# Attention operands in another order: scores and the first four heads' product first, the rest beside and behind the softmax factors

## The chip, the cores and the metric

The kernel runs on one core of one Trainium2 chip. The metric is the device time of one execution in microseconds; the kernel before has a median of 1142.3 us over 3 runs. Lower is better.

## The reference, cut to what matters

A graph attention layer over 2048 nodes of width 512 with 16 heads of width 32, followed by a feed-forward layer with routed experts, each added to its input. Only the first part of the attention layer bears on the change:

```python
xn = layernorm(x)                                    # 2048 x 512
seq = (xn @ W_seq).reshape(N, H, DH)                 # the product
score1 = einsum('nhd,d->hn', seq, a1)
score2 = einsum('nhd,d->hn', seq, a2)
scores = leaky_relu(score1[:, :, None] + score2[:, None, :], 0.2)
scores = scores + (1.0 - adj)[None] * -65500.0       # the mask
attn = softmax(scores, axis=-1)
hidden = einsum('hij,jhd->ihd', attn, seq)
x = x + elu(hidden.reshape(N, 512) @ W_out + b_out)
...                                                  # expert layer
```

## The kernel before, in words

Nodes are handled in 16 tiles of 128 rows. The kernel is written by hand, engine by engine: each of the five queues (SP for DMAs, POOL, PE, ACT, DVE) runs its instructions in the written order and waits on semaphores. Line numbers here are those of the kernel before.

**Attention operands** (`attention_operands`, L142 to L519, a block of its own that all engines leave together). SP loads `w_seq_t`, `a_rep`, `x` in four parts of four tiles and `w_seq` (L216 to L223). POOL builds a diagonal of `a1` and `a2` (L242 to L253), then waits for the third part of `x` and issues 16 DMAs that read the adjacency matrix and write it as 8-bit floats, `mask` (L255 to L257). PE first multiplies `w_seq_t` by the diagonal, so that the scores become a product of `xn` with a 32-column matrix `v` (L268). Every f16 operand is split into a high and a low part, and a product is three matmuls for each of four 128-row chunks, 12 in all.

For each tile: DVE normalizes (`norm`, L431), ACT rounds to the high part (`high`, L361), DVE subtracts for the low part (`low`, L437), PE transposes both parts (`turn`, 8 transposes, L284), ACT copies them out of PSUM (`copy_turned`, L366), PE multiplies by `w_seq` (`product`, 12 matmuls of 512 columns into `p_seq`, L293) and by `v` (12 matmuls of 32 columns into `p_s`, L293). ACT saves the product as `seq` (`save`, L371), DVE the scores as `a_all` and `b_all` (L443, L445). Mean and variance come from DVE in groups of 4, 4 and 8 tiles (`moments`, L410 to L417). From tile 8 on each PE step has more in it: `turn_scores` transposes two earlier tiles' scores (L315), and for tiles 8 to 11 `degree` (16 matmuls of 512 columns, L306) counts the neighbours of 512 nodes. `fill_empty` on DVE (L458, L461) then sets the mask's column of nodes without neighbours. The first `degree` waits for all 16 mask DMAs.

After tile 15 come the **softmax factors**: the maximum over the `b` scores (L505, POOL's all-reduce L259), five elementwise steps on DVE (L510 to L518), four exponentials on ACT (L398 to L401). SP writes the score rows to DRAM and reads the first two heads' rows back, broadcast to all partitions, as `a_row` (L226, L230). The block ends there.

**Heads** (`attention_heads`). For each head h DVE makes the operand `g` from `seq` and the factors (`operand`, L679 and L682, then `low_part`, L687 and L689, with ACT's rounding `high_part` L617 between), and 16 blocks of the attention matrix are compared with the score row: 10 or 11 by ACT (`over`, L653), the others by DVE (`own`, L755). DVE ands each with the mask (`pick`, L772 and L777). PE multiplies `pick` and `mask` by `g` (L849, L852): first the first 8 blocks into `acc_first`, then the same blocks into `acc_later`, then the last 8 blocks into both. ACT's and DVE's splits of `w_out`, the bias and the routing weights (`split_out`, L639 to L643, L751) stand in head 0.

## Time and profile before

| | us |
|---|---|
| median of 3 runs | 1142.3 (1140.52 to 1146.06) |
| the profiled execution, own time | 1146.57 |
| its span | 1144.8 |
| operands: from the start to DVE's first operation of the heads | 110.09 |
| first `pick` on DVE | 114.84 |
| first matmul of the heads on PE | 115.68 |
| last of the heads' transposing DMA starts | 496.4 |
| mean granted TensorE clock | 0.977 |

Over the whole span PE is busy 92%, DVE 74%, ACT 62% and POOL 12%. All starts are microseconds from the start of the span. In a timeline a row merges neighbouring instructions of one form; its second number is how long they took together, the bracket is the idle time before it with what ended it. Matmuls overlap: from one start to the next start is the time that a step takes on PE.

### The profile page before, as it was taken

Reading aid. Unit: us, or ns where it says so; the run is one execution under the profiler, and the core shown is the slowest. Engines: PE = TensorE matmul, PEld = TensorE weight load, DVE = VectorE, ACT = ScalarE, POOL = GpSimd, SP = SyncE. Lnnn points to the kernel's source line nnn. Section 1 sums busy time; section 2 is a strip of 40 time slices with the busy share of each in tenths; the row PEclk is TensorE's granted clock in tenths of the full one; section 3 lists DMA queues with packets and bytes.
Section 4 is the critical chain, followed back from the end, with each engine's and each line's share of the span. In section 5 each row is a group of like instructions: output and inputs, shape, how many; then the busy total and the mean of one; then the engine's idle time right before and its main releaser. Section 6 shows DMA issues by size and latency. Waiting matters only on the chain.

```text
span 1144.8 us, 31527 instructions
## 1 busy us (share of the span) xinstructions
PE 1057.1 (92%) x13144; PEld 807.9 (71%) x13144; DVE 850.2 (74%) x1472; ACT 709.3 (62%) x754; POOL 139.5 (12%) x179
## 2 busy tenths in 40 slices
PE   5886899999999999997889999999999999998997
PEld 4443899999999999963466766565656665655775
DVE  5544999999999999966878756666666666663564
ACT  3524999999999999945533045665655656653100
POOL 4000000000000000010100112212221222211640
PEclk9988899999999999998989999999999999998999
DMA  9912112132131113138672237776766767677751
GB/s 251 106 11 94 54 56 76 40 76 76 40 73 43 56 60 76 40 66 242 147 229 75 73 121 219 223 234 216 236 226 229 236 222 238 220 218 236 217 177 38
DMA packets 97869, 159.28 MB, mean 139 GB/s; under 512 B 38720, under 2 KB 38720, under 8 KB 95680
## 3 DMA queue, kind: packets, MB, share of 16 engines
q1 hardware_dynamic: 89520, 133.88, 36.7%
q0 software_dynamic: 8224, 23.60, 10.1%
q8 instruction: 95, 1.56, 0.6%
q14 instruction: 30, 0.25, 0.1%
HBM read 140.55 MB, written 21.10 MB: 141 GB/s over the span
## 4 chain that ended last, share of the span: by engine, by line
PE 54%; DVE 14%; ACT 14%; issue 5%; DMA 2%; SPq 0%; DVEq 0%; ACTq 0%
PE p_gate_up L1379 19%; ACT over L653 9%; PE p_expert_gate_up L1379 9%; PE p_down L1403 8%; PE p_expert_down L1379 5%; PE acc_later L849 5%; PE acc_later L852 3%; DVE own L755 3%; DVE pick L772 2%; PE p_y L964 2%; PE acc_first L849 1%; DVE pick L777 1%; PE p_x_turned L1413 1%; DMA xn_rows<-rows 1%; ACT gu L1499 1%
## 5 line engine op out<-in xcount | busy, mean ns | idle before, releaser
L653 ACT ACTIVATE over<-a_row,neg_b 128x2048 int8<-128x2048 f32 x172 | 331.8, 1997 | 0.0
L1379 PE MATMUL p_gate_up<-x_parts,w_shared_parts 128*128 128x256 f16 (+1 forms) x2112 | 249.5, 276 | 2.3 <-issue 2.2
L1379 PEld LDWEIGHTS p_gate_up<-x_parts,w_shared_parts 128*128 128x128 f16 x2112 | 207.4, 99 | 41.1 <-issue 3.0
L849 PE MATMUL acc_later<-g,pick 128*128 128x132 f16 x2560 | 234.5, 221 | 1.4 <-DVE pick L772 1.4
L852 PE MATMUL acc_later<-g,mask 128*128 128x66 f16 x2560 | 234.1, 196 | 0.0
L849 PEld LDWEIGHTS acc_later<-g,pick 128*128 128x128 fp8e4 x2560 | 232.2, 98 | 1.6 <-DVE pick L772 1.6
L852 PEld LDWEIGHTS acc_later<-g,mask 128*128 128x128 fp8e4 x2560 | 232.2, 98 | 0.0
L849 PE MATMUL acc_first<-g,pick 128*128 128x132 f16 x1536 | 147.5, 223 | 16.6 <-DVE pick L772 15.5
L849 PEld LDWEIGHTS acc_first<-g,pick 128*128 128x128 fp8e4 x1536 | 141.8, 100 | 19.8 <-issue 12.4
L1537 ACT ACTIVATE silu<-p_gate_up 128x256 f32<-128x256 f32 x88 | 33.9, 385 | 185.3 <-PE p_gate_up L1379 185.3
L852 PE MATMUL acc_first<-g,mask 128*128 128x66 f16 x1536 | 146.6, 198 | 0.0
L852 PEld LDWEIGHTS acc_first<-g,mask 128*128 128x128 fp8e4 x1536 | 141.4, 99 | 0.0
L1403 PE MATMUL p_down<-w_shared_parts,a_parts 128*128 128x512 f16 x528 | 128.4, 379 | 4.0 <-DVE a_parts L1680 4.0
L772 DVE TENSOR_TENSOR pick<-over,mask 128x512 int32<-128x512 int32 x172 | 117.4, 690 | 10.2 <-ACT over L653 9.8
L1379 PE MATMUL p_expert_gate_up<-gu,xg_t 128*128 128x512 f16 x480 | 110.1, 379 | 1.1 <-ACT xg_t L1504 1.1
L755 DVE TENSOR_SCALAR own<-a_row,neg_b 128x2048 uint8<-128x2048 f32 x84 | 107.8, 1283 | 0.0
L1653 DVE SCALAR_TENSOR_TENSOR gu<-w_raw,gu 128x1024 f16<-128x1024 f32 x82 | 97.5, 1219 | 0.0
L1676 DVE TENSOR_TENSOR a_parts<-silu,p_gate_up 128x256 f16<-128x256 f32 x88 | 37.0, 421 | 76.8 <-ACT silu L1537 76.4
L1707 DVE SCALAR_TENSOR_TENSOR dn<-w_raw,dn 128x1024 f16<-128x1024 f32 x40 | 49.0, 1225 | 59.8 <-ACT dn L1532 59.8
L1403 PEld LDWEIGHTS p_down<-w_shared_parts,a_parts 128*128 128x128 f16 x528 | 50.7, 98 | 56.0 <-DVE a_parts L1680 6.0
L1379 PEld LDWEIGHTS p_expert_gate_up<-gu,xg_t 128*128 128x128 f16 x480 | 46.9, 98 | 55.1 <-ACT xg_t L1504 1.3
L1499 ACT ACTIVATE gu<-w_raw 128x1024 f16<-128x1024 f32 x82 | 83.0, 1048 | 0.0
(204 smaller groups left out, 1351.5 us busy)
## 6 DMA issues: line engine op xcount, KB each, us to landing
w_raw<-in_w_gate_up SPq DMA_DIRECT2D x43, 1024.0 KB, 6.0
w_raw<-in_w_down SPq DMA_DIRECT2D x42, 512.0 KB, 4.7
a_row<-a_rows SPq DMA_DIRECT2D x16, 1024.0 KB, 4.7
y_rows<-y_out SPq DMA_DIRECT2D x40, 256.0 KB, 5.9
w_raw<-in_w_shared SPq DMA_DIRECT2D x11, 768.0 KB, 5.5
x<-in_x SPq DMA_DIRECT2D x8, 1024.0 KB, 7.7
mask<-in_adj_t POOLq DMA_DIRECT2D x16, 256.0 KB, 20.8
xn_rows<-rows SPq DMA_DIRECT2D x16, 256.0 KB, 2.8
```

The costliest lines, as they stand in the source:

```text
L653: act.activation(over[o % OVER][:], a_row[h % 2][:], ACT.Sign, scale=-1.0, bias=keep["neg_b"][:, h * T + j:h * T + j + 1]).then_inc(over_r ...
L755: dve.tensor_scalar(own[at % OWN][:], a_row[h % 2][:], keep["neg_b"][:, h * T + j:h * T + j + 1], float(TRUE), ALU.is_gt, ALU.mult).then_i ...
L772: dve.tensor_tensor(pick[j % RING][:].bitcast(I32), over[n % OVER][:].bitcast(I32), mask_words[:, j, :], ALU.bitwise_and).then_inc(over_us ...
L849: of_pick = pe.matmul(out, pick[j % RING][:, t * P:(t + 1) * P].bitcast(F8), operands[:, j, 0:2 * GW], start=(j == 0 and r == 0), stop=Fal ...
L852: of_mask = pe.matmul(out.rearrange("p (s c) -> p s c", s=2)[:, :, DH + 1:GW], mask[:, j, t * P:(t + 1) * P], operands[:, j, 2 * GW:3 * GW ...
L1379: mm = pe.matmul(out_ap, lhs(a, c), rhs(b, c), start=(n == 0), stop=(n == 3 * count - 1))
L1403: mm = pe.matmul(p_dn[m][:], a_parts[q][:, a, m * P:(m + 1) * P], w_sh[b][:, f, 2, :], start=(f == 0 and n == 0), stop=(f == FC - 1 and n ...
L1499: act.activation(gu16[:, 0, cs, :], gu_raw[q][:, cs, :], ACT.Copy, scale=WS).then_inc(gu_high, 1)
L1537: act.activation(silu[f % 2][:], p_gu[f % 2][:, 0:BLK], ACT.Silu, scale=1.0 / WS)\
L1653: dve.scalar_tensor_tensor(flat(gu16[:, 1, cs, :]), flat(gu_raw[q][:, cs, :]), WS, flat(gu16[:, 0, cs, :]), ALU.mult, ALU.subtract).then_i ...
L1676: dve.tensor_tensor(a_parts[q][:, 0, :], silu[q][:], up, ALU.mult).then_inc(a_high_ready, 1)
L1707: dve.scalar_tensor_tensor(flat(dn16[:, 1, :, :]), flat(dn_raw[k % 2]), WS, flat(dn16[:, 0, :, :]), ALU.mult, ALU.subtract).then_inc(dn_lo ...
```

## The change

The 16 tiles go through PE with a narrower product. `v` (32 columns) and the 128 columns of `w_seq` that belong to heads 0 to 3 stand side by side in `w_seq_parts`; `score(t)` is 12 matmuls of 160 columns into `p_a`. The other 384 columns are `finish(t)`, 12 matmuls into `p_b`: 7 of them stand behind `score` of tiles 3, 5, 7, 9, 11, 13 and 15, five more behind the last tile, then come the four `degree` blocks without a break, and the last four `finish` behind these. The transposed tile is written in place of its `x` tile instead of into a ring of two. Scores are transposed four tiles at a time. `operand(0)` needs only scores, factors and heads 0 to 3's product; DVE runs it and `low_part(0)`, then all four `fill_empty`, and then starts head 0. ACT saves `finish` 9 to 11 behind the exponentials, 12 to 15 behind the first four `over` of head 0. `split_out` moves from head 0 to head 1, since `wo` lies where `w_seq_parts` was. Statistics come in groups of four tiles, a tile at a time. On SP `a_rep` and the first part of `x` are issued ahead of `w_seq_t`; POOL sets `pass_row` after the diagonal. New waits: PE needs all 16 `finish` saved (`seq_saved`) before the first write of `acc_later`; SP needs 8 `finish` made before it loads `w_out`; DVE needs `seq_saved` for head 4. The two blocks of the program are one, and the two-tile loops are written out.

```diff
-DEGREE_AT = T // 2
-GROUPS = [(0, 4), (4, 8), (8, 16)]
+STATS_GROUP = 4
+SPREAD_AT, INVERT_AT, ROOT_AT = [3, 7], [4, 8], [3, 7]
+ROWS_GROUP, ROWS_LAG = 4, 1
+FINISH_AFTER = [3, 5, 7, 9, 11, 13, 15]
+SAVED_BEFORE, FINISH_LATE = 9, 12
...
+    xn_t = x_all[:].bitcast(F16).rearrange("p t (r c m) -> p t r c m", r=2, c=KC)
...
+        sp.dma_start(a_rep[:], io["a_rep"]).then_inc(a_in, 16)
+        load_x(0)
+        sp.dma_start(w_seq_t[:], io["w_seq_t"].rearrange("(c p) k -> p c k", p=P)).then_inc(wt_in, 16)
+        sp.dma_start(w_seq[:], io["w_seq"].rearrange("(c p) k -> p c k", p=P)).then_inc(w_in, 16)
+        for r in range(1, 4):
+            load_x(r)
+
+        sp.wait_ge(rows_saved, T // ROWS_GROUP)
+        sp.dma_start(dram["a_rows"], s_t).then_inc(rows_out, 16)
+        sp.wait_ge(rows_out, 16)
+        for q in range(2):
+            sp.dma_start(keep["a_row"][q][:], dram["a_rows"][q:q + 1, :].broadcast_to([P, N]))\
...
+        def score(t):
+
+            pe.wait_ge(xn_t_ready, t + 1)
+            wait_from(pe, seq0_saved, t - 1)
+            wait_from(pe, scores_saved, t - 1)
+            product(p_a[t % 2][:, 0:2 * H + P], t, (0, 2 * H + P)).then_inc(scored, 1)
+
+        def finish(t):
+
+            if t == 0:
+                pe.wait_ge(w_low, 2)
+            wait_from(pe, seq_saved, t - 1)
+            product(p_b[t % 2][:, 0:D - P], t, (2 * H + P, 2 * H + D)).then_inc(finished, 1)
...
-
-
-                pe.wait_ge(scores_saved, max(DEGREE_AT + pair, 2 * pair + 2))
-                for q in range(2):
-                    tr = pe.transpose(p_s[(pair + 1) % 2][0:H, (q + 1) * P:(q + 2) * P], a_all[:, :, 2 * pair + q], ident[:])
-                tr.then_inc(rows_turned, 1)
...
-                    product(p_seq[q][:], xs, lambda r, c: w_parts[r][:, c, :])
-                    if isinstance(t, int) and t > DEGREE_AT:
-
-                        pe.wait_ge(rows_saved, t - DEGREE_AT)
-                    product(p_s[q][:, 0:2 * H], xs, lambda r, c: v_parts[r][:, c, :]).then_inc(projected, 1)
-                    if isinstance(t, int) and 0 <= t - DEGREE_AT < T // 2 - 1:
-                        turn_scores(t - DEGREE_AT)
-                    if isinstance(t, int) and 0 <= t - DEGREE_AT < N // 512:
-                        degree(t - DEGREE_AT)
...
+        for t in range(T):
+            if t + 1 < T:
+                turn(t + 1)
+            score(t)
+            if t in FINISH_AFTER:
+                finish(FINISH_AFTER.index(t))
+            if t >= ROWS_GROUP and t % ROWS_GROUP == ROWS_LAG:
+                turn_scores(t // ROWS_GROUP - 1)
+        for t in range(len(FINISH_AFTER), FINISH_LATE):
+            finish(t)
+            if t == len(FINISH_AFTER):
+                turn_scores(T // ROWS_GROUP - 1)
+        for b in range(N // 512):
+            degree(b)
+        for t in range(FINISH_LATE, T):
+            finish(t)
+
+    def save_rest(act, t):
+        act.wait_ge(finished, t + 1)
+        act.activation(keep["seq"][:, 1:KC, t, :], p_b[t % 2][:, 0:D - P].rearrange("p (c d) -> p c d", c=KC - 1),
+                       ACT.Copy, scale=1.0 / WS).then_inc(seq_saved, 1)
...
+        def save(t):
+            act.wait_ge(scored, t + 1)
+            act.activation(keep["seq"][:, 0, t, :], p_a[t % 2][:, 2 * H:2 * H + P], ACT.Copy, scale=1.0 / WS)\
+               .then_inc(seq0_saved, 1)
...
+        act.wait_ge(factors_in, 1)
+        act.activation(keep["e_pos"][:], ea[:], ACT.Exp).then_inc(exps_ready, 1)
+        act.activation(keep["e_neg"][:], eb[:], ACT.Exp).then_inc(exps_ready, 1)
+        act.activation(keep["fac"][:, :, 0], z[:].rearrange("p h t -> p (h t)"), ACT.Exp).then_inc(exps_ready, 1)
+        act.activation(keep["fac"][:, :, 1], m[:].rearrange("p h t -> p (h t)"), ACT.Exp).then_inc(exps_ready, 1)
+        for t in range(SAVED_BEFORE, FINISH_LATE):
+            save_rest(act, t)
...
+        def save_scores(t):
+
+            dve.wait_ge(seq0_saved, t + 1)
+            dve.tensor_scalar(ab_all[:, :, :, t].rearrange("p w h -> p (w h)"), p_a[t % 2][:, 0:2 * H],
+                              1.0 / WS, None, ALU.mult).then_inc(scores_saved, 1)
...
+        for t in range(T):
+            if t + 3 < T:
+                norm(t + 3)
+            if t + 2 * STATS_GROUP < T:
+                moments(t + 2 * STATS_GROUP)
+            if t + 2 < T:
+                low(t + 2)
+            if t >= 1:
+                save_scores(t - 1)
+            if t in SPREAD_AT:
+                spread(2 + SPREAD_AT.index(t))
+            if t in INVERT_AT:
+                invert(2 + INVERT_AT.index(t))
+            if t > ROWS_GROUP and t % ROWS_GROUP == ROWS_LAG + 1:
+                save_rows(t // ROWS_GROUP - 1)
+        save_scores(T - 1)
...
+        save_rows(T // ROWS_GROUP - 1)
+        dve.wait_ge(max_all, 1)
...
+    def fill_empty(dve, b):
+
+        cols = slice(b * 512, (b + 1) * 512)
+        words = slice(b * 128, (b + 1) * 128)
+        dve.wait_ge(counted, b + 1)
...
+        sp.wait_ge(keep["seq_made"], T // 2)
         sp.dma_start(keep["w_out_raw"][:], io["w_out"].rearrange("(c p) k -> p c k", p=P)).then_inc(w_in, 16)
...
-                if n == HIGH_AT and h == 0:
+                if h == 0 and n < T - FINISH_LATE:
+                    save_rest(act, FINISH_LATE + n)
+                if n == HIGH_AT and h == 1:
                     split_out()
...
+            if h == 0:
+                dve.wait_ge(keep["exps_ready"], 2)
+                dve.wait_ge(keep["seq0_saved"], T)
+                dve.wait_ge(keep["seq_made"], T // 2)
+            if h == PER_GROUP:
+                dve.wait_ge(keep["seq_saved"], T)
...
-        dve.memset(acc_later[:, LATER_BANKS - 1, 2 * GW:PER_BANK * 2 * GW], 0.0).then_inc(folded, 1)
         operand(0)
         low_part(0)
+        dve.wait_ge(keep["exps_ready"], 4)
+        for b in range(N // 512):
+            fill_empty(dve, b)
```

**PE, tile 8 before.** The instructions of one tile: 8 transposes, the product, the scores, two f32 transposes of scores, a degree block, and the next tile's transposes.

```order
L284 MATMUL p_xt<-ident,xn_parts 128x128 x8
L293 MATMUL p_seq<-w_seq_part,xn_t 128x512 x12
L293 MATMUL p_s<-v_part,xn_t 128x32 x12
L315 MATMUL p_s<-ident,a_all 16x128 x2
L306 MATMUL p_w<-mask,ones 128x512 x16
L284 MATMUL p_xt<-ident,xn_parts 128x128 x8
L293 MATMUL p_seq<-w_seq_part,xn_t 128x512 x12
L293 MATMUL p_s<-v_part,xn_t 128x32 x12
L315 MATMUL p_s<-ident,a_all 16x128 x2
L306 MATMUL p_w<-mask,ones 128x512 x16
```

The change cuts this row of 12 and its neighbour of 12 apart in another way.

**PE, tiles 2 to 5 of the change.** `p_a` is the 160-column product, `p_b` the 384-column one.

```order
L254 MATMUL p_xt<-ident,xn_parts 128x128 x8
L263 MATMUL p_a<-w_seq_part,x 128x160 x12
L254 MATMUL p_xt<-ident,xn_parts 128x128 x8
L263 MATMUL p_a<-w_seq_part,x 128x160 x12
L263 MATMUL p_b<-w_seq_part,x 128x384 x12
L254 MATMUL p_xt<-ident,xn_parts 128x128 x8
L263 MATMUL p_a<-w_seq_part,x 128x160 x12
L254 MATMUL p_xt<-ident,xn_parts 128x128 x8
L263 MATMUL p_a<-w_seq_part,x 128x160 x12
L263 MATMUL p_b<-w_seq_part,x 128x384 x12
L287 MATMUL p_w<-ident,ab_all 16x128 x4
```

The 512- and 32-column products became one of 160; every second tile has one of 384 behind it.

**PE, from the last tile to the heads, in the change.**

```order
L254 MATMUL p_xt<-ident,xn_parts 128x128 x8
L263 MATMUL p_a<-w_seq_part,x 128x160 x24
L263 MATMUL p_b<-w_seq_part,x 128x384 x24
L287 MATMUL p_w<-ident,ab_all 16x128 x4
L263 MATMUL p_b<-w_seq_part,x 128x384 x48
L300 MATMUL p_w<-mask,ones 128x512 x64
L263 MATMUL p_b<-w_seq_part,x 128x384 x48
```

The degree blocks, between tiles before, follow 12 of the 16 wide products; four more stand between them and the first head's matmuls.

**ACT, from the exponentials' end to head 0's seventh comparison, before.**

```order
L617 ACTIVATE g<-g 128x16x66 [waits weighted]
L653 ACTIVATE over<-a_row,neg_b 128x2048 [waits rows_in0]
L653 ACTIVATE over<-a_row,neg_b 128x2048 x6
L617 ACTIVATE g<-g 128x16x66 [waits weighted]
L639 ACTIVATE wo<-w_out_raw 128x2048 [waits w_out_in]
L641 ACTIVATE bias<-b_raw 128x512 [waits b_out_in]
L643 ACTIVATE wr<-wr_raw 128x68 [waits w_route_in]
L653 ACTIVATE over<-a_row,neg_b 128x2048
```

Seven comparisons follow each other, and the splits for the output projection follow the second head's rounding.

**ACT, the same place in the change.**

```order
L335 ACTIVATE seq<-p_b 128x3x128 [waits seq_made] x3
L621 ACTIVATE g<-g 128x16x66 [waits weighted]
L657 ACTIVATE over<-a_row,neg_b 128x2048 [waits rows_in0]
L335 ACTIVATE seq<-p_b 128x3x128 [waits seq_made]
L657 ACTIVATE over<-a_row,neg_b 128x2048
L335 ACTIVATE seq<-p_b 128x3x128 [waits seq_made]
L657 ACTIVATE over<-a_row,neg_b 128x2048
L335 ACTIVATE seq<-p_b 128x3x128 [waits seq_made]
L657 ACTIVATE over<-a_row,neg_b 128x2048
L335 ACTIVATE seq<-p_b 128x3x128 [waits seq_made]
L657 ACTIVATE over<-a_row,neg_b 128x2048 x3
L621 ACTIVATE g<-g 128x16x66 [waits weighted]
L657 ACTIVATE over<-a_row,neg_b 128x2048
```

The save of a wide product (`seq<-p_b`) stands behind each of the first four comparisons and waits for PE; the three splits are gone from this head.

**DVE, from the last factors to the first pick, in the change** (before, the mask's `empty` and `mask` rows stand among the tiles 8 to 12).

```order
L699 TENSOR_TENSOR g<-g 128x16x66 [waits high_ready]
L701 TENSOR_SCALAR g<-g 128x16x66 [waits low_ready]
L513 TENSOR_SCALAR empty<-p_w 128x512 [waits counted,exps_ready]
L516 TENSOR_TENSOR mask<-mask,empty 128x16x128 [waits degree_read]
L513 TENSOR_SCALAR empty<-p_w 128x512 [waits counted]
L516 TENSOR_TENSOR mask<-mask,empty 128x16x128 [waits degree_read]
L513 TENSOR_SCALAR empty<-p_w 128x512 [waits counted]
L516 TENSOR_TENSOR mask<-mask,empty 128x16x128 [waits degree_read]
L513 TENSOR_SCALAR empty<-p_w 128x512 [waits counted]
L516 TENSOR_TENSOR mask<-mask,empty 128x16x128 [waits degree_read]
L775 MEMSET acc_later 128x264 [waits mask_filled]
L787 TENSOR_TENSOR pick<-over,mask 128x512 [waits over_ready,rows_in0]
L767 TENSOR_SCALAR own<-a_row,neg_b 128x2048
```

All four fills of the mask now stand between head 0's operand and its first pick.

## Rows read from the trace of the kernel before

**Rows 1.** Timeline of PE, one tile with its degree block: start us, us, operation, idle before.

```profile
61.82 6.37 PE L306 MATMUL p_w<-mask,ones 128*128 128x512 fp8e4 x16 [6.22 <-DMA mask<-in_adj_t]
68.03 0.61 PE L284 MATMUL p_xt<-ident,xn_parts 128*128 128x128 f16 x8
68.47 2.75 PE L293 MATMUL p_seq<-w_seq_part,xn_t 128*128 128x512 f16 x12
71.06 0.45 PE L293 MATMUL p_s<-v_part,xn_t 128*128 128x32 f16 x12
71.37 0.38 PE L315 MATMUL p_s<-ident,a_all 128*16 128x128 f32 x2
71.58 3.61 PE L306 MATMUL p_w<-mask,ones 128*128 128x512 fp8e4 x16
75.04 0.61 PE L284 MATMUL p_xt<-ident,xn_parts 128*128 128x128 f16 x8
```

**Rows 2.** Timeline of PE: first product, a stall, first head.

```profile
21.26 3.64 PE L293 MATMUL p_seq<-w_seq_part,xn_t 128*128 128x512 f16 x12 [0.19 <-ACT xn_t L366]
24.73 0.45 PE L293 MATMUL p_s<-v_part,xn_t 128*128 128x32 f16 x12
...
35.06 0.62 PE L284 MATMUL p_xt<-ident,xn_parts 128*128 128x128 f16 x8 [3.20 <-DVE xn_parts L437]
...
115.68 0.27 PE L849 MATMUL acc_first<-g,pick 128*128 128x132 f16 x1 [12.16 <-DVE pick L772]
```

**Rows 3.** Windows: us of window, busy us (count) of PE to POOL, clock, DMA share, GB/s.

```profile
60.00:70.00 10.00, 8.18 (x32) 3.44 (x33) 1.74 (x2) 1.25 (x2) 0.00 (x0) 0.66 0.03 4
...
120.00:124.00 4.00, 3.73 (x43) 3.29 (x40) 4.00 (x5) 4.00 (x3) 0.00 (x0) 0.50 0.00 0
```

**Rows 4.** Timeline of DVE, from the first statistics to the first pick.

```profile
9.80 2.47 DVE L410 BATCH_NORM_STATS2 stats<-x 128x6 f32<-128x512 f32 x4 [9.80 <-DMA x<-in_x]
...
16.42 2.29 DVE L472 SCALAR_TENSOR_TENSOR w_seq_part<-w_seq,w_seq_part 128x2048 f16<-128x2048 f32 x1 [1.11 <-ACT w_seq_part L346]
...
22.36 2.47 DVE L410 BATCH_NORM_STATS2 stats<-x 128x6 f32<-128x512 f32 x4
...
68.23 0.69 DVE L458 TENSOR_SCALAR empty<-p_w 128x512 uint8<-128x512 f32 x1 [12.18 <-PE p_w L306]
...
71.16 0.54 DVE L431 TENSOR_SCALAR xn_stage<-x,mv,rstd 128x512 f32<-128x512 f32 x1
71.62 0.69 DVE L437 TENSOR_TENSOR xn_parts<-xn_stage,xn_parts 128x512 f16<-128x512 f32 x1
...
104.85 0.43 DVE L510 TENSOR_TENSOR z<-a_all,b_top 128x256 f32<-128x256 f32 x1 [0.36 <-POOL b_top L259]
...
110.09 0.28 DVE L758 MEMSET acc_later<- 128x264 f32 x1 [2.32 <-PEq L144]
...
114.84 0.69 DVE L772 TENSOR_TENSOR pick<-over,mask 128x512 int32<-128x512 int32 x1 [0.22 <-ACT over L653]
...
124.02 0.69 DVE L777 TENSOR_TENSOR pick<-own,mask 128x512 int32<-128x512 int32 x1
```

**Rows 5.** Timeline of POOL: issue of the mask's 16 DMAs.

```profile
18.21 8.93 POOL L257 DMA_DIRECT2D mask<-in_adj_t  x16 [9.09 <-DMA x<-in_x]
```

**Rows 6.** Timeline of ACT: one tile's copies, and the first head.

```profile
68.75 1.02 ACT L366 ACTIVATE xn_t<-p_xt 128x1024 f16<-128x1024 f16 x1 [14.19 <-PE p_xt L284]
69.67 0.62 ACT L361 ACTIVATE xn_parts<-xn_stage 128x512 f16<-128x512 f32 x1
70.19 0.59 ACT L371 ACTIVATE seq<-p_seq 128x512 f32 x1
...
112.74 13.35 ACT L653 ACTIVATE over<-a_row,neg_b 128x2048 int8<-128x2048 f32 x7
...
126.97 1.89 ACT L639 ACTIVATE wo<-w_out_raw 128x2048 f16<-128x2048 f32 x1
```

**Rows 7.** The page's part 5, the head stage's accumulating product on PE.

```profile
L849 PE MATMUL acc_later<-g,pick 128*128 128x132 f16 x2560 | 234.5, 221 | 1.4 <-DVE pick L772 1.4
```

More of the change, by code:

```diff
@@ L105, in peeled_both @@
     body(count - 1, False, True)
-def rolled(eng, first, last, count, body):
-    for i in range(first):
-        body(i)
-    with eng.Fori(first, last) as i:
-        body(i)
-    for i in range(last, count):
-        body(i)
-def tile_there(t):
-    return not isinstance(t, int) or 0 <= t < T
 def wait_from(eng, sem, value):
@@ L519, in _, with attention_heads @@
             dve.wait_ge(mask_filled, N // 512)
-def attention_heads(nc, ctx, sem, io, dram, keep):
+    return sync, gpsimd, tensor, scalar, vector, save_rest, fill_empty
+def attention_heads(nc, ctx, sem, io, dram, keep, save_rest, fill_empty):
     sb, ps, _ = make_tools(nc, ctx)
@@ L779, in vector @@
                     m += 1
-                if h == 0 and j == LOW_AT + 1:
+                if h == 1 and j == LOW_AT + 1:
                     split_out(0, keep["wo"][:, 1], keep["w_out_raw"][:], keep["wo"][:, 0])
@@ L879, in tensor @@
                 weigh(h, j, firsts)
+            if h == 0:
+                pe.wait_ge(keep["seq_saved"], T)
+                pe.wait_ge(folded, 1)
             wait_from(pe, later_read, h)
@@ L1784, in program @@
                 keep["w_seq_t"] = fsb("w_seq_t", [P, KC, D], F32)
-                keep["w_seq_parts"] = [fsb(f"w_seq_part{r}", [P, KC, D], F16) for r in range(2)]
             keep["over"] = [esb(f"over{r}", [P, N], I8) for r in range(OVER)]
@@ L1790, in program @@
             keep["heads_t"] = esb("heads_t", [P, H // PER_GROUP, T, 2, P], F16)
+            with ExitStack() as first:
+                fsb, _, _ = make_tools(nc, first)
+                keep["w_seq_parts"] = [fsb(f"w_seq_part{r}", [P, KC, 2 * H + D], F16) for r in range(2)]
             keep["wo"] = esb("wo", [P, 2, KC, D], F16)
@@ L1794, in program @@
         keep["w_sh"] = [w_all[:, :, r] for r in range(2)]
+        keep["seq0_saved"], keep["seq_made"], keep["seq_saved"] = sem("seq0_saved"), sem("seq_made"), sem("seq_saved")
+        keep["exps_ready"] = sem("exps_ready")
         keep["rows_in"] = [sem(f"rows_in{q}") for q in range(2)]
@@ L1811, in program @@
             keep["g"] = [asb(f"g{q}", [P, T, G_COLS], F16) for q in range(2)]
-            attention_operands(nc, io, dram, keep, ident)
-            heads = attention_heads(nc, during, sem, io, dram, keep)
+            with ExitStack() as only:
+                operands = attention_operands(nc, only, sem, io, dram, keep, ident)
+            heads = attention_heads(nc, during, sem, io, dram, keep, *operands[5:])
         with ExitStack() as late:
@@ L1836, in _ @@
         def _(sp):
+            operands[0](sp)
             heads[0](sp)
@@ L1846, in _ @@
         def _(pe):
+            operands[2](pe)
             heads[3](pe)
@@ L1852, in _ @@
         def _(act):
+            operands[3](act)
             heads[1](act)
@@ L1858, in _ @@
         def _(dve):
+            operands[4](dve)
             heads[2](dve)
```

569 lines of the change are left out of this document (261 added, 308 removed).

## The prediction

> **What bounds the kernel now.** I read PE's timeline first, one tile with its degree block [rows 1]. From start to start a tile costs PE 0.44 us of transposes, 2.59 of product, 0.31 of scores and 0.21 for two turned score tiles, and a degree block 3.46 (71.58 to 75.04). PE runs without a gap there, so in tiles 8 to 15 its own work sets the pace. Then I looked for what stands between such stretches. Ahead of the first degree block PE waits 6.22 us for the mask [rows 1], 3.20 us at tile 3 for DVE, which works through eight tiles' statistics, and 12.16 us between the last score and the first head [rows 2], while DVE, POOL, ACT and SP make factors and score rows. After such a wait PE is also slow: in the window 60 to 70 us the granted clock is 0.66, in 120 to 124 it is 0.50, which is 1.2 of 2.4 GHz [rows 3]. The degree block behind the mask took 6.21 us (61.82 to 68.03) instead of 3.46.
>
> DVE's timeline gives the other end [rows 4]: the factors begin at 104.85, the heads at 110.09 and the first `pick` comes at 114.84. From there PE, ACT and DVE are all nearly full for 380 us; I take that stage as fixed, so the answer is how much earlier the first picks come. All positions are in the profiled execution (1146.57 us), which is 4.3 above the median of 1142.3; I subtract the shift from the median.
>
> **Step 1, the start.** Between the first part of `x` at 9.80 [rows 4] and its third at 18.21, where POOL issues the mask [rows 5], three megabyte transfers land (`w_seq`, two parts of `x`): 2.8 us each. The swap on SP brings the first part to about 7.0 and `w_seq_t` to 9.8; the second part stays at about 15.4, the mask's issue at 18.2 too. DVE now wants the second part early: statistics 2.47 us for four tiles, about 0.6 for mean and variance, `low(1)` 0.69, the inverse 0.2, `norm(2)` 0.46 (71.16 to 71.62), the split of `v` 0.3: 20.1. Then ACT's larger weight split must be there (three quarters of about 1.9, behind two copies of 0.92 and 0.52 [rows 6]), about 21.7, DVE's counterpart is three quarters of 2.29 [rows 4], 1.7, and `norm(3)`, one tile's statistics and `low(2)` are 0.46 + 0.62 + 0.69. So PE turns tile 2 at about 25.2. `pass_row` on POOL moves two short operations ahead of a wait that lasts until 18.2: nothing.
>
> **Step 2, PE's work from there to the last degree block.** A matmul of 512 columns takes 2.59/12 = 0.216 us, one of 32 takes 0.31/12 = 0.026. By columns, 160 are 0.068 and 384 are 0.162; on the straight line between both rows they are 0.076 and 0.165. I take 0.82 us for `score` and 1.95 for `finish`, near the former, as the 32-column row is the odd one. The Trainium skill (TensorE: Matmul & The Clock Gate, back-to-back issue gap) gives for real weight-load and matmul streams about 81 ns at 128 columns and 131 at 512; by an estimate from it a `score` costs 0.2 us more and a `finish` 0.6 less, the sum some 4 us less. The rows disagree at both ends (8 transposes of 128 columns in 0.44 are 55 ns, 512 columns 216), and the measurement decides.
> Still to do: 14 turns x 0.44 = 6.2; 15 scores x 0.82 = 12.3; 12 finishes x 1.95 = 23.4; 16 turned score tiles = 1.7; 4 degree blocks x 3.46 = 13.8. Together 57.4.
>
> **Step 3, what PE will wait.** For tiles 3 and 4 it waits for `low` on DVE, whose step with statistics is about 1.8 us plus ACT's save in front of `save_scores`: tile 4 turns at 29.5, where PE's own work would be at 27.7: 1.8. PE starts slow, as now (the first product took 3.47 instead of 2.59 [rows 2]): 0.9. Two groups of mean, variance and inverse, 0.8 each, of which half is hidden: 0.9. In steady state two tiles cost PE 2 x 1.26 + 1.95 = 4.47, ACT 2 x (0.92 + 0.52) [rows 6] plus saves of about 0.9 = 3.8, DVE 3.7. So PE sets the pace, and the last degree block ends at 25.2 + 57.4 + 3.6 = **86.2**. The first needs the mask only at 72.4; it lands at 61.8 [rows 1]. That 6.22 us wait is gone, with 10 us to spare.
>
> **Step 4, from there to the picks.** DVE fills the last quarter of the mask (68.23 to 71.16, 2.93), clears a bank (0.2) and picks at **89.5**: 25.3 earlier than 114.84. Its other work is covered: the last score is at about 60.5, score rows are turned and copied by 66, factors end near 69, exponentials near 70, `operand(0)` and `low_part(0)` by 76, when the first degree block ends. SP's row DMAs have until 88 as well; the end of the block with its barrier (2.32 us of idle DVE [rows 4]) goes in the same cover.
> ACT has the new wait: behind its first comparison it waits for `finish(12)`, 86.2 + 1.95. Four comparisons of 1.91 [rows 6] and four saves of 0.42 bring the fifth to 97.6; before it was ready at 112.74 + 5 x 1.91 = 122.3: 24.7 earlier. DVE would take it at about 98. The six comparisons queued behind wait with it; nobody needs them before.
> PE makes four finishes first and reaches head 0 at 94.0, only 21.7 earlier than 115.68. But for the first eight blocks it needs their picks; the eighth was made at 124.02 to 124.71 [rows 4], so now at about 99.6, and PE has only 42 pairs of matmuls at 0.092 [rows 7] = 3.9 us to do until then. Without that cover it would cost up to 3.6. The wait for `seq_saved` (about 95) ends earlier still. `split_out` (1.89 us and two short ones of ACT [rows 6]) moves one head on: work conserved, some 0.3 us either way.
> **Sum:** 25.3 by DVE, 24.7 by ACT, taken as 25.0. As a check by gaps: mask wait 6.2, the slow degree block 2.7, stall 3.2, 11.3 from the last turned scores (12.16 before 115.68) to the pick, 7.8 of finishes moved behind, 2.1 by narrower matmuls: 33.3 gained; last fill 3.1, waits of step 3 3.6, less done by 25.2 1.9: 24.7 left. On the profiled execution 1121.6, on the median **1117.3 us**.
>
> **Rivals.**
> *PE never waits.* Step 3 vanishes because DVE's and ACT's queues keep ahead: 3.6 more, **1113.7**. Against: `low(4)` stands behind a save that waits for PE.
> *The queues pace the tiles.* Turning tile t+1, its copy 0.92, `high` 0.52, a save 0.3, `save_scores` 0.2, `norm` 0.46, statistics 0.62, `low` 0.69 and the turn 0.44 follow one another for each two tiles: 4.15 us without handovers, of eight. At 0.15 each it is 5.3 instead of 4.47, over seven pairs, with the wider matmuls of the straight line (15 x 0.1 + 12 x 0.03 = 1.9): 7.7 later, **1125.0**. For it speaks that this is nearly PE's own pace; against it that the statistics end at tile 7.
> *PE stays at 1.2 GHz (slower).* The first half is cut into 0.82 us products with waits. If the clock stayed at 0.50 as in 120 to 124 until the degree blocks, the 43.6 us of work ahead of them would double: 43.6 later instead of 25 earlier, **1160.9**. It decides from 25/43.6 = 57% of that work at the low clock. For it: that window had PE busy 3.73 of 4.00 us and the clock was still low. Against it: tiles 5 on leave PE hardly any gap, and in rows 1 PE was back at full pace after 6 us of unbroken matmuls. The Trainium skill (same page, Part 1) says that the clock is low by default and that sustained activity releases it; the row of 0.50 agrees for sparse work.
> *The mask arrives no earlier than it must.* If its DMAs, in the same bandwidth as before, landed 10 us later there would be nothing to lose yet; the whole gain goes only with 35 us more, or if the long head stage absorbs the shift: **1141**. Nothing in the rows asks for either; I leave it for the case that the stage before the heads is not what sets the end.
>
> **How the numbers follow.** Forecast 0.62 (1115 to 1121 on its own, from 0.5 us either way in each step), PE without waits 0.12, paced by the queues 0.18, 1.2 GHz 0.04, nothing gained 0.04. The low end is the never-waiting case with 2 us for the saved idle time around the moved splits and an earlier `x`; the high end the paced case with 1.5 us more. That gives 1111.5 to 1126.5, which leaves out the last two cases and the tails, some 0.15. A measurement of this kernel tells 0.5% (5.7 us) from no change; all cases but the last two are beyond it: faster 0.92, same 0.04, slower 0.04.
>
> **What would show it.** In the profile after: the first 384-column product ends near 33; pairs of tiles take about 4.5 us on PE; no wait for the mask; degree blocks back to back, 13.8 us, ending near 86; granted clock 1.00 from 35 to 94; first pick at 89 to 90, ACT idle about 13 us before its second comparison, the last heads' DMA at about 471 instead of 496.4. I am wrong if the tiles take over 5 us a pair, if the fills of the mask or the first heads wait for something else, or if the head stage takes longer than 382 us between first pick and that DMA.

## The result, and the profile after

The changed kernel takes 1126.23 us (median of 4 runs, 1124.96 to 1127.09) beside 1142.88 for the kernel before (4 runs, 1140.52 to 1146.06): ratio 0.9857, 95% interval 0.9834 to 0.9879. That is 16.7 us faster where 25.0 were forecast; the time lies above the 1115 to 1121 us that the forecast itself allowed, and 0.3 us inside the upper end of its whole range. The profiled execution took 1125.56 us, with a span of 1123.8 and a mean granted clock of 0.988.

First the timeline of PE, with columns as in [rows 1]. The first row answers to step 1, the five from 39.10 are one pair of tiles, the others are the steps behind the tiles and answer to [rows 1, 2].

```profile
24.94 1.04 PE L254 MATMUL p_xt<-ident,xn_parts 128*128 128x128 f16 x8 [2.67 <-DVE xn_parts L433]
25.76 1.81 PE L263 MATMUL p_a<-w_seq_part,x 128*128 128x160 f16 x12
...
31.19 2.11 PE L263 MATMUL p_b<-w_seq_part,x 128*128 128x384 f16 x12
...
38.66 0.60 PE L287 MATMUL p_w<-ident,ab_all 128*16 128x128 f32 x4
39.10 0.61 PE L254 MATMUL p_xt<-ident,xn_parts 128*128 128x128 f16 x8
39.54 0.99 PE L263 MATMUL p_a<-w_seq_part,x 128*128 128x160 f16 x12
40.37 0.61 PE L254 MATMUL p_xt<-ident,xn_parts 128*128 128x128 f16 x8
41.84 0.99 PE L263 MATMUL p_a<-w_seq_part,x 128*128 128x160 f16 x12 [0.86 <-DVE ab_all L451]
42.67 2.11 PE L263 MATMUL p_b<-w_seq_part,x 128*128 128x384 f16 x12
44.62 0.61 PE L254 MATMUL p_xt<-ident,xn_parts 128*128 128x128 f16 x8
...
69.45 7.96 PE L263 MATMUL p_b<-w_seq_part,x 128*128 128x384 f16 x48
77.25 13.98 PE L300 MATMUL p_w<-mask,ones 128*128 128x512 fp8e4 x64
91.07 7.96 PE L263 MATMUL p_b<-w_seq_part,x 128*128 128x384 f16 x48
98.87 0.22 PE L864 MATMUL acc_first<-g,pick 128*128 128x132 f16 x1
```

The start is as forecast (24.94, forecast 25.2), and so are the products: `score` 0.83 us from start to start (39.54 to 40.37), `finish` 1.95 (42.67 to 44.62). The degree blocks run in one piece, 13.82 us, without a bracket: there is no wait for the mask. But they begin at 77.25 and end at 91.07, 4.9 us later than the forecast 86.2. The pair of tiles shows where that comes from: from turn to turn it takes 5.52 us (39.10 to 44.62), 5.96 where `turn_scores` stands in it, and before its second `score` PE waits 0.86 us for DVE's `ab_all`. This wait occurs six times: 0.83, four times 0.86, 0.79, together 5.06 us. The forecast had a pair of 4.47 us and no such wait.

To see who is late, ACT's timeline of the same pair and then DVE's.

```profile
39.74 1.02 ACT L362 ACTIVATE x<-p_xt 128x1024 f16<-128x1024 f16 x1 [2.27 <-PE p_xt L254]
40.66 0.62 ACT L358 ACTIVATE xn_parts<-xn_stage 128x512 f16<-128x512 f32 x1
41.18 0.27 ACT L367 ACTIVATE seq<-p_a 128x128 f32<-128x128 f32 x1
41.34 0.49 ACT L335 ACTIVATE seq<-p_b 128x384 f32<-128x384 f32 x1
41.71 1.03 ACT L362 ACTIVATE x<-p_xt 128x1024 f16<-128x1024 f16 x1
```

```profile
41.49 0.21 DVE L451 TENSOR_SCALAR ab_all<-p_a 128x32 f32<-128x32 f32 x1 [2.06 <-ACT seq L367]
```

Read them backwards. PE's `score` at 41.84 needs the other buffer of `p_a` free; DVE empties it at 41.49 (`save_scores`) and waits for ACT's `save` of the same tile (41.18). That `save` had been possible since about 36.7, when PE finished that `score` and began the wide product. In the 2.27 us before 39.74 ACT did nothing: its next instruction was the copy of the *next* turned tile, and PE turned that tile only after the wide product. So a 0.27 us save stood 4.5 us behind a copy and a rounding (0.92 + 0.52) that it had nothing to do with. The kernel makes DVE wait for ACT's `save` because both read one bank of PSUM; the Trainium skill (PSUM — Partial Sum Buffer, PSUM bank collisions raise a hardware error) says that two engines must not access one bank and quadrant at the same time, reads included. No run here took that wait away, so none shows it.

Behind the tiles, DVE's timeline answers to [rows 4], POOL's to [rows 5] and ACT's to [rows 6].

```profile
7.06 2.47 DVE L406 BATCH_NORM_STATS2 stats<-x 128x6 f32<-128x512 f32 x4 [7.06 <-DMA x<-in_x]
...
15.14 2.47 DVE L406 BATCH_NORM_STATS2 stats<-x 128x6 f32<-128x512 f32 x4 [1.36 <-DMA x<-in_x]
...
80.98 0.69 DVE L513 TENSOR_SCALAR empty<-p_w 128x512 uint8<-128x512 f32 x1 [0.28 <-PE p_w L300]
...
92.00 2.29 DVE L516 TENSOR_TENSOR mask<-mask,empty 128x2048 int32<-128x2048 int32 x1
94.42 0.28 DVE L775 MEMSET acc_later<- 128x264 f32 x1
94.60 0.67 DVE L787 TENSOR_TENSOR pick<-over,mask 128x512 int32<-128x512 int32 x1
```

```profile
18.48 9.03 POOL L241 DMA_DIRECT2D mask<-in_adj_t  x16 [13.14 <-DMA x<-in_x]
```

```profile
78.81 1.99 ACT L657 ACTIVATE over<-a_row,neg_b 128x2048 int8<-128x2048 f32 x1
93.22 0.49 ACT L335 ACTIVATE seq<-p_b 128x384 f32<-128x384 f32 x1 [12.41 <-PE p_b L263]
```

Loads, mask and fills lie where steps 1 and 4 put them, and everything from 91.07 on follows at the forecast distance: the pick comes 3.5 us behind the last degree block (forecast 3.3), at 94.60, which is 20.2 earlier than before. ACT's new wait, 12.41 us, costs PE almost nothing, as forecast: its short waits for picks in `acc_first` add up to 3.4 us, and before, without the 12.16 us ahead of head 0, to 4.1.

The page's part 5 answers to [rows 7], and the windows (columns as in [rows 3]) show the clock, first from the tiles to head 0, then in head 1.

```profile
L864 PE MATMUL acc_later<-g,pick 128*128 128x132 f16 x2560 | 236.0, 221 | 3.4 <-DVE pick L787 3.4
```

```profile
35.00:65.00 30.00, 24.95 (x276) 20.09 (x276) 15.54 (x42) 18.87 (x38) 0.00 (x0) 1.00 0.91 92
...
91.00:99.00 8.00, 8.00 (x53) 4.83 (x51) 7.57 (x12) 5.78 (x6) 0.00 (x0) 1.00 0.00 0
...
140.00:142.00 2.00, 0.22 (x5) 0.06 (x2) 2.00 (x4) 2.00 (x2) 0.00 (x0) 1.00 0.00 0
142.00:144.00 2.00, 0.34 (x7) 0.34 (x8) 2.00 (x3) 1.33 (x1) 0.00 (x0) 0.98 0.00 0
144.00:146.00 2.00, 2.00 (x28) 2.00 (x26) 2.00 (x5) 1.76 (x2) 0.00 (x0) 0.50 0.00 0
146.00:148.00 2.00, 2.00 (x33) 2.00 (x32) 2.00 (x4) 0.76 (x1) 0.00 (x0) 0.66 0.84 287
148.00:150.00 2.00, 2.00 (x49) 2.00 (x47) 2.00 (x6) 1.86 (x2) 0.00 (x0) 1.00 0.58 238
```

The wait of PE for a `pick` in `acc_later` has grown from 1.4 us to 3.4. It lies in head 1 (140.2 to 143.66), behind the moved `split_out`, and after it PE runs at 1.2 GHz: 28 matmuls in the 2 us from 144, where there are 49 from 148. From the first pick to the start of the heads' last transposing DMA it is 384.0 us (94.60 to 478.57) where it was 381.6 (114.84 to 496.42). The head stage, which the forecast took as fixed, gives back 2.4 us. DVE's timeline shows what stood ahead of the `pick` that PE waited for:

```profile
133.97 0.69 DVE L787 TENSOR_TENSOR pick<-over,mask 128x512 int32<-128x512 int32 x1 [3.36 <-ACT over L657]
...
137.64 2.28 DVE L763 SCALAR_TENSOR_TENSOR wo<-w_out_raw,wo 128x2048 f16<-128x2048 f32 x1
...
140.59 1.22 DVE L745 TENSOR_TENSOR sums<-sums,counts 128x1024 f32<-128x1024 f32 x1
...
142.92 0.68 DVE L787 TENSOR_TENSOR pick<-over,mask 128x512 int32<-128x512 int32 x1
```

First DVE waits 3.36 us for a comparison that ACT's three splits push back; then come DVE's own three splits, 2.95 us from 137.64 to 140.59.

### The profile page after: what moved, and what is told of

It is laid out like the page before. It is cut to its first block, busy times and chain, and to the rows that moved or that the text cites. A ratio compares the mean times of both kernels' runs of the same rounds, so it can differ in the third digit from the quotient of the medians.

```text
span 1123.8 us, 31417 instructions
## 1 busy us (share of the span) xinstructions
PE 1052.2 (94%) x13144; PEld 815.8 (73%) x13144; DVE 848.4 (75%) x1455; ACT 710.0 (63%) x768; POOL 139.7 (12%) x179
## 4 chain that ended last, share of the span: by engine, by line
PE 61%; DVE 16%; ACT 12%; issue 7%; DMA 3%; SPq 1%; DVEq 0%; ACTq 0%
PE p_gate_up L1397 19%; PE p_expert_gate_up L1397 9%; PE p_down L1421 8%; ACT over L657 7%; PE acc_later L864 5%; PE p_expert_down L1397 5%; PE acc_later L867 3%; DVE own L767 3%; DVE pick L787 3%; PE p_b L263 2%; PE p_y L982 2%; DVE pick L792 2%; PE acc_first L864 2%; PE p_w L300 1%; PE p_x_turned L1431 1%
## 5 line engine op out<-in xcount | busy, mean ns | idle before, releaser
L864 PE MATMUL acc_first<-g,pick 128*128 128x132 f16 x1536 | 144.0, 221 | 3.6 <-DVE pick L787 3.4
L864 PEld LDWEIGHTS acc_first<-g,pick 128*128 128x128 fp8e4 x1536 | 139.3, 98 | 6.0 <-DVE pick L787 5.1
L867 PE MATMUL acc_first<-g,mask 128*128 128x66 f16 x1536 | 143.1, 196 | 0.0
```

The costliest lines, as they stand in the source:

```text
L864: of_pick = pe.matmul(out, pick[j % RING][:, t * P:(t + 1) * P].bitcast(F8), operands[:, j, 0:2 * GW], start=(j == 0 and r == 0), stop=Fal ...
L867: of_mask = pe.matmul(out.rearrange("p (s c) -> p s c", s=2)[:, :, DH + 1:GW], mask[:, j, t * P:(t + 1) * P], operands[:, j, 2 * GW:3 * GW ...
```

## The experiments

Theory A: the 8.3 us that are missing are (1) the six waits behind ACT's order, about 5, (2) the head stage, about 2.4, most of it from `split_out` in head 1, and (3) a remainder of the size by which two profiled executions differ. Rivals: (B) the queues are full and any order would take as long; (C) the loss in the heads comes from the new start of head 0, not from `split_out`. Two more questions belong to the prediction: how much of the gain is the order of the degree blocks alone, and what the moved `finish` and the swapped loads are worth.

All times below are medians; the ratio is to runs of the kernel before on the same chip (1142.63 us for the first four, 1141.71 for the last four). "First pick" and "last DMA" (the heads' last transposing one) are starts in the profiled execution, us. Kernels whose head stage is alike agree in "between" within 0.06 us (the change, e1, e3, e8; before and e4; e2 and e5), so a difference of 1 us there is far from chance.

| kernel | time | ratio (95%) | first pick | last DMA | between |
|---|---|---|---|---|---|
| before | 1142.88 | 1 | 114.84 | 496.42 | 381.58 |
| the change | 1126.23 | 0.9857 (0.9834 to 0.9879) | 94.60 | 478.57 | 383.97 |
| e1_save_first | 1120.98 | 0.9807 (0.9791 to 0.9824) | 89.44 | 473.37 | 383.93 |
| e2_split_head0 | 1123.45 | 0.9836 (0.9813 to 0.9859) | 94.72 | 477.30 | 382.58 |
| e3_late_weights | 1122.88 | 0.9831 (0.9813 to 0.9849) | 91.86 | 475.81 | 383.95 |
| e4_before_degree_last | 1131.97 | 0.9905 (0.9890 to 0.9919) | 104.09 | 485.73 | 381.64 |
| e5_all_three | 1116.03 | 0.9762 (0.9745 to 0.9779) | 86.29 | 468.89 | 382.60 |
| e6_before_split1 | 1147.07 | 1.0039 (1.0025 to 1.0053) | 112.95 | 497.11 | 384.16 |
| e7_finish_ahead | 1135.02 | 0.9929 (0.9916 to 0.9943) | 102.33 | 487.25 | 384.92 |
| e8_weights_first | 1127.33 | 0.9872 (0.9857 to 0.9887) | 95.43 | 479.40 | 383.97 |

**e1_save_first**: the change, with ACT's save ahead of the next tile's copy and rounding.

```diff
         for t in range(T):
+            if t >= 1:
+                save(t - 1)
             if t + 1 < T:
                 copy_turned(t + 1)
             if t + 3 < T:
                 high(t + 3)
-            if t >= 1:
-                save(t - 1)
```

> The change with one edit: on ACT the save of scores (save(t-1)) stands ahead of copy_turned(t+1) and high(t+3). Theory A (the 0.86 us waits of PE ahead of every second score come from save_scores(t-2), which hangs on a save queued behind a copy that waits for the turn behind the wide product): the six waits go, a pair of tiles falls from 5.52-5.96 to 4.5-4.9 us, the last degree block ends near 86 instead of 91.1, first pick near 89.5, median about 1121.5 (4.5 to 5 us under the change). Rival B (PE would then wait for low or copy_turned instead, since turn, copy, high, save, low form the same ring): the waits only change their name, pair still above 5.3, median within 1.5 us of the change (1126).

PE's timeline of this kernel, one pair of tiles and the end:

```profile
38.45 0.61 PE L254 MATMUL p_xt<-ident,xn_parts 128*128 128x128 f16 x8
38.90 0.99 PE L263 MATMUL p_a<-w_seq_part,x 128*128 128x160 f16 x12
39.73 0.61 PE L254 MATMUL p_xt<-ident,xn_parts 128*128 128x128 f16 x8
40.18 1.00 PE L263 MATMUL p_a<-w_seq_part,x 128*128 128x160 f16 x12
41.02 2.11 PE L263 MATMUL p_b<-w_seq_part,x 128*128 128x384 f16 x12
42.97 0.61 PE L254 MATMUL p_xt<-ident,xn_parts 128*128 128x128 f16 x8
...
72.09 13.98 PE L300 MATMUL p_w<-mask,ones 128*128 128x512 fp8e4 x64
85.91 7.96 PE L263 MATMUL p_b<-w_seq_part,x 128*128 128x384 f16 x48
```

The brackets are gone in all pairs (one wait of 0.29 us is left, at the last tile), the pair takes 4.52 us (4.95 with `turn_scores`), the degree blocks end at 85.91 and the first pick is at 89.44. The forecast had 4.47, 86.2 and 89.5. One `save` moved ahead on one engine is worth 5.2 us, and B falls: the queues had room, only the order was wrong. The time interval of this kernel does not touch that of the change.

**e2_split_head0**: the change, with `split_out` in head 0 again, on ACT and DVE.

```diff
-                if n == HIGH_AT and h == 1:
+                if n == HIGH_AT and h == 0:
                     split_out()
...
-                if h == 1 and j == LOW_AT + 1:
+                if h == 0 and j == LOW_AT + 1:
```

> The change with the split of w_out, bias and routing weights back in head 0 (ACT at its seventh comparison, DVE behind low_part). Theory A (in head 1 the split lets PE idle 3.4 us, after which its clock is at 0.50 for some 4 us, against 1.4 us of idle at full clock in head 0 of the kernel before): the 3.4 us wait shrinks to about 1.5, no window of 0.50 behind it, median about 1124 (2 us under the change), last transposing DMA of the heads near 476.5 instead of 478.6. Rival B (ACT and DVE are full, so the split costs the same in any head): the wait moves to head 0 with the same length, median within 0.7 us of the change.

PE's longest wait is 2.30 us (before 119.41) and the head stage takes 382.58 us, 1.4 less than in the change. By time alone the intervals overlap; the positions in the trace carry the verdict. It returns a good half of the 2.4. Neither theory has it all: the wait shrinks, but to 2.30 us where A had 1.5, and the lower clock stays, 0.58 and 0.56 in the two windows from 120 on.

**e3_late_weights**: the change, with the split of the 384 wide columns of `w_seq` one tile later on ACT and two on DVE, so that the preparation of tile 2 isn't behind it. They are needed only at the first `finish`.

```diff
-        split_weights(1)
         for t in range(T):
...
+            if t == 0:
+                split_weights(1)
...
-        low_weights(1)
         for t in range(T):
...
+            if t == 1:
+                low_weights(1)
```

> The change with the split of the 384 wide columns of w_seq moved: on ACT behind high(3), on DVE behind low(3), out of the way of the third tile. Theory A (tile 2 turns at 24.9 because norm(3), statistics and low(2) stand behind 1.9 us of wait and 1.7 us of split on DVE): tile 2 turns near 21.5 to 22, but DVE's split then comes ahead of save_scores(0) and delays tile 4; PE's pace of 5.5 us a pair begins about 1.5 us earlier, first pick 93 instead of 94.6, median about 1124.7. Rival B (the start does not matter, the first wide product waits for the split anyway): first wide product still at 31, median 1126 within 0.7.

Tile 2 is turned at 22.02 instead of 24.94, the first wide product starts at 28.45 instead of 31.19, and 2.7 us of that reach the first pick (91.86). B falls; A had the direction, but expected the pick only at 93. Here too the time intervals overlap, and the positions carry the verdict.

**e4_before_degree_last**: the kernel before, with its four degree blocks behind the last tile and the fills behind the factors. Products keep their 512 columns.

```diff
-                    if isinstance(t, int) and 0 <= t - DEGREE_AT < N // 512:
-                        degree(t - DEGREE_AT)
...
             turn_scores(T // 2 - 1)
+            for b in range(N // 512):
+                degree(b)
...
-                    if isinstance(t, int) and 0 <= t - DEGREE_AT - 1 < N // 512:
-                        fill_empty(t - DEGREE_AT - 1)
...
+            for b in range(N // 512):
+                fill_empty(b)
```

> The kernel before with one edit: the four degree blocks behind the last tile on PE, the four fills of the mask behind the factors on DVE; products as before (512 + 32 columns), heads as before. Theory A (most of the gain is the mask's transfer and the softmax chain covered by other work, not the split of the product): the 6.2 us wait and the slow block go, tiles end near 81 instead of 103.5, the degree blocks cover the factors, fills end near 97.5, first pick near 102.5 instead of 114.8, median about 1130.5. Rival B (the gain needs the narrow products): first pick not before 108, median above 1136.

The wait for the mask is gone, the blocks take 13.98 us in one piece (81.69 on), and the first pick comes 10.7 us earlier than before (104.09, 1.6 later than A had it). By ratio that move saves 0.95% of the time where the change saves 1.43%, so more than half of the change's gain; it needs neither the narrower product nor the cut at head 4.

**e5_all_three**: the three diffs above in one kernel, e1, e2 and e3.

> The change with three edits together: ScalarE saves the scores of the tile before ahead of the copy of the turned tile, the last parts of the layer are split in head 0 again, and the wide part of w_seq is split later. Each alone moved the last head's transposing DMA from 478.57 to 473.37, 477.30 and 475.81, so 5.2, 1.3 and 2.8 us. Theory A (the three are different waits, one after the other): the gains add to 9.3, the DMA starts near 469.3, first pick near 87, time about 1117. Rival B (the early weights hide behind the same wait as the scores' copy, so two of them are one): DMA near 472, time about 1120. With A's start the first wide product ends near 30 and the pair of tiles stays at 4.5 to 4.9.

The first pick is at 86.29 and the last DMA at 468.89: 9.7 us earlier than in the change, where the three single gains add to 5.2 + 1.3 + 2.8 = 9.3. So they are three separate losses, as A had it, and rival B of this run falls. At 0.9762 it is the fastest kernel of the study: 25.7 us below the 1141.71 of the kernel before, and 10.2 below the change.

**e6_before_split1**: the kernel before, with nothing but `split_out` moved from head 0 to head 1 (the edit of e2, the other way round).

```diff
-                if n == HIGH_AT and h == 0:
+                if n == HIGH_AT and h == 1:
                     split_out()
...
-                if h == 0 and j == LOW_AT + 1:
+                if h == 1 and j == LOW_AT + 1:
```

> The kernel before with only the split of the last layer's parts moved from head 0 to head 1. Theory A (the split costs more in head 1, since by then the picks are no further ahead than the copies): a wait of TensorE near 3.4 us in head 1 in place of 1.4 in head 0, the clock down to its lower level behind it for some 4 us, and the time 1.4 to 2.5 us above the kernel before. Rival B (the cost belongs to the change's later first pick and the longer lists of picks, not to the place): no change within 0.7 us and a wait of 1.4.

Windows of head 1 in this kernel:

```profile
158.00:160.00 2.00, 0.61 (x14) 0.45 (x10) 2.00 (x4) 2.00 (x2) 0.00 (x0) 1.00 0.03 8
160.00:162.00 2.00, 0.00 (x0) 0.00 (x0) 2.00 (x4) 1.73 (x1) 0.00 (x0) 1.00 0.00 0
162.00:164.00 2.00, 1.82 (x29) 1.68 (x30) 2.00 (x4) 1.36 (x2) 0.00 (x0) 0.80 0.00 0
164.00:166.00 2.00, 2.00 (x27) 2.00 (x25) 2.00 (x3) 1.16 (x1) 0.00 (x0) 0.50 0.63 176
```

The same picture as in the change: a wait of 3.45 us before 162.06, then the lower clock. The head stage takes 384.16 us, 2.6 more than before, and the time is 0.39% higher (interval 0.25 to 0.53%), 2.9 to 6.1 us, more than the 1.4 to 2.5 that A expected. Behind the last DMA of the heads the two traces take the same (648.0 us and 648.4), so the traces show 2.6 us of it and no more. The move of `split_out` costs these 2.6 by itself, with the old start of the heads; C falls for it. This execution also says something of the base of the forecast: up to head 1 it runs the code of the kernel before, and its first pick is at 112.95, not 114.84. Its first degree block began 0.6 us earlier and took 5.08 us where [rows 1] has 6.37.

**e7_finish_ahead**: `FINISH_LATE` 16 for 12, so all wide products stand ahead of the degree blocks.

```diff
-SAVED_BEFORE, FINISH_LATE = 9, 12
+SAVED_BEFORE, FINISH_LATE = 9, 16
```

> The change with all sixteen wide products ahead of the degree blocks (FINISH_LATE 16 for 12), so nothing of the sequence product is left beside the softmax factors. Theory A (TensorE bounds the stage up to the degree): four products of 1.95 us come ahead of the degree, which ends near 98.9 in place of 91.07; the first pick comes 7.8 us later and the four products fill no idle time any more: time 1132 to 1134. Rival B (ScalarE and the queues bound it, so the products fit into waits): the pick 2 to 4 us later, time 1128 to 1130. Rival C: TensorE, idle from the degree's end, comes to the heads at 1.2 GHz for some us and loses 2 more: 1135.

The first pick is 7.7 us later (102.33), as four products of 1.95 ask. PE then has nothing to do until the picks, and the windows show the start of head 0:

```profile
98.00:103.00 5.00, 0.95 (x5) 0.22 (x3) 4.40 (x6) 1.89 (x1) 0.00 (x0) 0.98 0.00 0
103.00:107.00 4.00, 2.53 (x27) 2.13 (x28) 4.00 (x8) 0.80 (x1) 0.00 (x0) 0.50 0.00 0
107.00:111.00 4.00, 3.78 (x46) 3.57 (x45) 4.00 (x6) 4.00 (x4) 0.00 (x0) 0.50 0.00 0
```

After 4.19 us without work PE is at 1.2 GHz to beyond 111, where in the change it was at 1.00 throughout. The head stage is 0.95 us longer (384.92 to 383.97), half of what C of this run expected. The same edit takes the four saves out of ACT's head 0, so 0.95 is what is left of both. A is right on the pick, B falls. By ratio the four late `finish` are worth 0.72% of the time, 8.2 us.

**e8_weights_first**: the change with the loads on SP in their order before (`w_seq_t`, `a_rep`, `x0`).

```diff
+        sp.dma_start(w_seq_t[:], io["w_seq_t"].rearrange("(c p) k -> p c k", p=P)).then_inc(wt_in, 16)
         sp.dma_start(a_rep[:], io["a_rep"]).then_inc(a_in, 16)
         load_x(0)
-        sp.dma_start(w_seq_t[:], io["w_seq_t"].rearrange("(c p) k -> p c k", p=P)).then_inc(wt_in, 16)
```

> The change with the first loads in their order before: w_seq_t, then a_rep, then x0. By the traces x0's statistics start at 7.06 in place of 9.80 and w_seq_t comes 2.7 us later in the change. Theory A (the first wide product waits for the x0 chain and the split of the weights in turn, so the order of two loads shifts both by under a microsecond): within 0.7 us of the change. Rival B (the statistics of x0 set the start): 2 to 3 us slower than the change, the second tile turned near 27.5 in place of 24.94.

Statistics start at 9.29 instead of 7.06, the second part's at 15.76 instead of 15.14, tile 2 is turned at 25.55 instead of 24.94, the first pick is 0.8 us later. The times don't tell this kernel and the change apart; by position it is 0.8 us later at the pick and at the last DMA, just beyond the 0.7 of A and far from the 2 to 3 of B, which falls. Of the 2.2 us only 0.6 arrive at PE: in the change DVE idled 1.36 us for the second part of `x`, and that idle time takes up the rest, as DVE goes to the second part's statistics without a pause here.

## Why the prediction was wrong in size

Two of its own signs of being wrong came true: pairs of tiles over 5 us, and a head stage over 382 us.

**The start** held: `x0` at 7.06 (forecast 7.0), second part at 15.14 (15.4), mask at 18.48 (18.2), tile 2 at 24.94 (25.2). e3 shows that this was no floor: the forecast had named the larger weight split as what tile 2 waits for, and did not ask whether it had to stand there.

**PE's work** held: `score` 0.83 and `finish` 1.95 us where 0.82 and 1.95 were taken. That is 69 ns for 160 columns, 162 for 384 and, from 13.82/64, 216 for 512. The sustained figures that the prediction quoted from the Trainium skill (TensorE: Matmul & The Clock Gate, back-to-back issue gap; about 81 ns at 128 columns, 131 at 512) lie above the 69 ns of the 160 columns and below the 216 ns of the 512, so this trace does not agree with them.

**What PE will wait** is the step that failed, in its sentence on the steady state: "So PE sets the pace", with 4.47 us for a pair. It added up the work of each queue and compared the sums (PE 4.47, ACT 3.8, DVE 3.7). The sums were right, as e1 shows, but a queue that is 85% full can still be late: ACT idled 2.27 us at the head of the pair, held by an instruction that waited for PE, and did all its work after that. The real pace was 5.74 on average (39.10 to 62.06 over four pairs), and the six waits, 5.06 us, are nearly the whole difference: from tile 2's turn to the last degree block the forecast had 57.4 + 3.6 = 61.0 us, the change took 66.13, and e1 61.07. The rival *the queues pace the tiles* named the outcome (5.3 us a pair, 1125.0). Its chain was right up to `save_scores`, but it went on through `norm`, statistics and `low`, and these are not in it: a wait of PE ends on `ab_all` each time. It also had 1.9 us for wider matmuls that did not come, and nothing for the 2.1 us of the heads. So it came near the time by luck: two errors cancel.

The 3.6 us for the start were right as a sum and not in their parts. In e1 the waits behind tile 2's turn are nearly nil; the time is in slow matmuls instead (the `score` at 25.67 takes 1.60 us from start to start).

**From there to the picks** held: 3.5 us from the last block to the pick (3.3), no wait for the mask, ACT's second comparison harmless. The late `finish` paid as the forecast's gap sum had it (7.8 us; e7 7.7 at the pick).

**The head stage as fixed, `split_out` at 0.3 us either way**, is the second step that failed, by about 2 us. "Work conserved" was true of ACT's 1.89 us and false of the time, and DVE's half of the splits, 2.95 us, was not in the term at all. In head 1 of the change the three splits (129.40 to 131.87 on ACT, right behind the rounding of the next `g`) push a comparison back by 2.5 us; DVE waits 3.36 us for it, then makes its own splits, PE waits 3.44 for the pick behind them, and then PE's clock falls. In head 0 of the kernel before the same splits made DVE wait 2.55 and PE 1.41, and the clock stayed. What differs can be read from DVE's timeline: its wait is 0.8 us longer, and in head 1 an addition to `sums` (1.13 us, 140.59 to 141.72), which head 0 does not have, stands between the splits and the pick. Together that is 1.9 of the 2.0 us by which PE's wait grew; no run took ACT's part, DVE's part and the addition apart. e6 measures 2.6 us for this step and e2 gives back 1.4. What the remaining 1.0 us is (e2 and e5 382.6, before and e4 381.6) stays open. Two things in the traces bear on it. The wait of e2 is 0.9 us longer than that of the kernel before and the lower clock follows it. And the kernel before enters head 0 at the lower clock (0.50 in 120 to 124), which the change does not; by e7 a start like that costs about 0.95 us, so the 381.6 seem to hold a loss that the change was spared.

**The base.** The forecast counted from a profiled execution that was 4.3 us above the median, and took its shift off the median. Two profiled executions of the same code had their first pick 1.9 us apart (before and e6). In total: 25.0 forecast, less 5.1 for the pace up to the pick, less 2.1 for the heads (2.4 less the 0.3 allowed), is 17.8, which is the 17.85 by which the last DMA came earlier. The median moved 16.7 (interval of the ratio: 13.8 to 19.0); the 1.1 between is within what the base leaves open: counted from e6's first pick in place of 114.84 the last DMA would be 16.0 us earlier, not 17.85.

**The other rivals.** *PE never waits* and *PE stays at 1.2 GHz* did not happen: the granted clock is 1.00 in every window from 30 to 108 us. e7 shows the piece of the latter that exists, at the start of head 0. The row of 0.50 that the prediction called sparse work had PE busy 3.73 of 4.00 us. *Nothing gained* falls with the first pick 20.2 us earlier.

## What to carry to other kernels

Equal sums of work on each queue say nothing about waits. For a pipeline with double buffers, write down for one period the order on each engine and ask of each short instruction that frees a buffer what stands before it: if that waits for work further along, the short one is late by all of it. Put the instruction that frees a buffer ahead of the one that waits for the next item (5.2 us here for one line's move). When a piece of work is moved "to another place where there is also time", look at what else both engines have to do there, and count its part on each engine: the same splits, 2.5 us on ACT and 2.95 on DVE, cost 2.6 us more in head 1 than in head 0. And fill a wait before a new phase with work for TensorE: in the change the clock was 1.00 at the start of head 0, in e7, without that work, 0.50.
